# Softmax row sums taken from 64 ones columns of the values operand, and division by Ln and Exp on ScalarE

### What is the reference?

```python
xn = layernorm(x)
qkv = xn @ qkv_w.T + qkv_b                 # 16 heads of 64
attn = softmax(q @ k.T / 8)                # 2048 x 2048 for each head
out = (attn @ v) @ proj_w.T + proj_b
# experts: 8, FF 4096, top 2 by the gate
h = gelu(xn @ w1[e] + b1[e])
ffn = sum_e comb[e] * (h @ w2[e] + b2[e])
y = x + out + ffn
```

### Which lines change?

The values operand gets 192 columns for each pair of heads: values of head 0, 64 ones, values of head 1. Each head multiplies with 128 neighbouring columns, so one PSUM bank holds 64 rows of the product and 64 rows that all hold the sums. ScalarE takes Ln of the sums and then Exp of the negative, for each head, and four steps later VectorE multiplies the product rows, from PSUM, with that reciprocal. The copies out of PSUM, the VectorE reciprocal and split, and the two selh matmuls go. Three table sets are loaded by instructions of the program: sqrt, natural_log_exp_and_others, gelu. Buffers move in the arena, and the ones are written by 16 memsets in place of one.

```diff
-    v_sb = at("v_sb", [128, 16 * 16 * 65], BF16, 0)
+    v_sb = at("v_sb", [128, 16 * HP * 192], BF16, 0)
...
+            c0 = (kt * HP + p) * 192 + h * 64
             t = mm(tmax(ev, v_ready, bfree(ab)) if kt == 0 else [ev],
-                   bank(ab)[0:65, :],
-                   v_sb[:, (kt * 16 + 2 * p + h) * 65:(kt * 16 + 2 * p + h) * 65 + 65],
+                   bank(ab), v_sb[:, c0:c0 + 128],
                    pt[sl][:, :], start=(kt == 0), stop=(kt == 15), inc=True)
...
-                e1 = act(tmax(t, oU_free[i], ln_all), oU[i][h * 64:(h + 1) * 64, :],
-                         bank(ab)[0:64, :], AF.Identity)
-                e2 = act(tmax(t, ss_free[i], t_ss[i]), ssum[i][h * 32:h * 32 + 1, :],
-                         bank(ab)[64:65, :], AF.Identity)
-                bdone(ab, e1, e2)
-                av_ev[h] = tmax(e1, e2)
-                if h == 1:
-                    norm(p, qc, i)
+                norm(p, qc, h, t)
...
-    def norm(p, qc, i):
-        evs = tmax(av_ev[0], av_ev[1])
-        t1 = dve(tmax(evs, sr_free[i], ln_all), lambda e: e.reciprocal(srec[i][:, :], ssum[i][:, :]))
-        ss_free[i] = t1
-        t2 = dve([t1], lambda e: e.tensor_copy(srhi[i][:, :], srec[i][:, :]))
-        t3 = dve([t2], lambda e: e.tensor_tensor(srlo[i][:, :], srec[i][:, :],
-                                                 srhi[i][:, :], ALU.subtract))
+    def norm(p, qc, h, t):
+        ab = AVB[h]
+        lo = slice(h * 64, (h + 1) * 64)
+        ot = slice(64 - h * 64, 128 - h * 64)
+        t1 = act(tmax(t, ls_free[h], ln_all), lnS[lo, :], bank(ab)[ot, :], AF.Ln)
+        t2 = act(tmax(t1, rc_free[h]), rec[lo, :], lnS[lo, :], AF.Exp, scale=-1.0)
+        ls_free[h] = t2
 
         def fin():
-            ab = AVB[1]
-            mm(tmax(t3, bfree(ab)), bank(ab), selh[:, :], srhi[i][:, :],
-               start=True, stop=False)
-            t = mm([], bank(ab), selh[:, :], srlo[i][:, :], start=False, stop=True,
-                   inc=True)
-            sr_free[i] = t
-            t4 = dve(tmax(t, evs, ao_free),
-                     lambda e, o=aoutT[:, p * 2048 + qc * QC:p * 2048 + (qc + 1) * QC]:
-                     e.tensor_tensor(o, oU[i][:, :], bank(ab), ALU.mult))
-            bdone(ab, t4)
-            oU_free[i] = t4
-            ao_tok.append(t4)
+            t3 = dve(tmax(t2, t1, t, ao_free),
+                     lambda e, o=aoutT[lo, p * 2048 + qc * QC:p * 2048 + (qc + 1) * QC]:
+                     e.tensor_tensor(o, bank(ab)[lo, :], rec[lo, :], ALU.mult))
+            bdone(ab, t3)
+            rc_free[h] = t3
+            ao_tok.append(t3)
 
-        norm_later.append(fin)
+        norm_later.append((st["j"] + 4, fin))
 
+    b.emit("scalar", [], lambda e: e.preload_act_table_set("natural_log_exp_and_others"))
...
-                    if norm_later and h == 0 and kt == 10:
-                        norm_later.pop(0)()
+                    if norm_later and st["j"] >= norm_later[0][0]:
+                        norm_later.pop(0)[1]()
```

More of the change, by code:

```diff
@@ L118, in build_program @@
     d_sel = nc.dram_tensor("sel", [8, 1024], BF16, kind="ExternalInput").ap()
-    d_selh = nc.dram_tensor("selh", [33, 128], BF16, kind="ExternalInput").ap()
     d_iota = nc.dram_tensor("iota8", [128, 8], F32, kind="ExternalInput").ap()
@@ L126, in build_program @@
     sel = nc.alloc_sbuf_tensor("sel_sb", [8, 1024], BF16)
-    selh = nc.alloc_sbuf_tensor("selh_sb", [33, 128], BF16)
     iota8 = nc.alloc_sbuf_tensor("iota8_sb", [128, 8], F32)
@@ L151, in at @@
         return nc.alloc_sbuf_tensor_at(name, shape, dtype, offset=abase + off)
-    v_sb = at("v_sb", [128, 16 * 16 * 65], BF16, 0)
-    qT = [at(f"qT{i}", [128, S], BF16, 33280 + i * 8192) for i in range(2)]
-    kT = [at(f"kT{i}", [128, S], BF16, 37376 + i * 8192) for i in range(2)]
-    qx = [[at(f"qx{i}{h}", [65, S], BF16, 49664 + i * 16384 + h * 8192)
+    v_sb = at("v_sb", [128, 16 * HP * 192], BF16, 0)
+    qT = [at(f"qT{i}", [128, S], BF16, 49152 + i * 8192) for i in range(2)]
+    kT = [at(f"kT{i}", [128, S], BF16, 53248 + i * 8192) for i in range(2)]
+    qx = [[at(f"qx{i}{h}", [65, S], BF16, 65536 + i * 16384 + h * 8192)
            for h in range(2)] for i in range(2)]
-    kx = [[at(f"kx{i}{h}", [65, S], BF16, 53760 + i * 16384 + h * 8192)
+    kx = [[at(f"kx{i}{h}", [65, S], BF16, 69632 + i * 16384 + h * 8192)
            for h in range(2)] for i in range(2)]
[L160 to L166, removed]
+    pt = [at(f"pt{i}", [128, QC], BF16, 98304 + i * 1024) for i in range(NPT)]
+    lnS = at("lnS", [128, QC], F32, 106496)
+    rec = at("rec", [128, QC], F32, 108544)
+    wqk = [[at(f"wqk{i}{u}", [128, 1024], BF16, 114688 + i * 4096 + u * 2048)
             for u in range(2)] for i in range(2)]
     b2f32 = at("b2f32", [8, 1024], F32, 151552)
-    xin = [at(f"xin{i}", [128, 1024], F32, 49664 + i * 4096) for i in range(NT)]
+    xin = [at(f"xin{i}", [128, 1024], F32, 49152 + i * 4096) for i in range(NT)]
     wvbf = at("wvbf", [128, 8192], BF16, 126976)
@@ L272, in build_program @@
             dma_in([], qkvb[:, :], d_qkvb)
-            dma_in([], selh[:, :], d_selh)
             dma_in([], sel[:, :], d_sel)
@@ L295, in build_program @@
     t_eps = dve([], lambda e: e.memset(epscol[:, :], 1e-5))
-    v_ap = v_sb[:, :].rearrange("p (k h c) -> p k h c", k=16, c=65)
-    t_vones = dve([], lambda e, a=v_ap[:, :, :, 64:65]: e.memset(a, 1.0))
+    v_ap = v_sb[:, :].rearrange("p (k g b c) -> p k g b c", k=16, b=3, c=64)
+    t_vones = tmax(*(dve([], lambda e, a=v_ap[:, kt, :, 1, :]: e.memset(a, 1.0))
+                     for kt in range(4)))
     xnT_r = xnT[:, :].rearrange("p (d t) -> p d t", d=ND)
@@ L340, in ln_norm @@
             bdone(bk, ln_tok[tt])
+    b.emit("scalar", [], lambda e: e.preload_act_table_set("sqrt_and_others"))
     sd0 = ln_stats(0)
@@ L357, in build_program @@
                 for h in range(2)] for i in range(2)]
-    t_ss = [dve([ln_all], lambda e, a=ssum[i][:, :]: e.memset(a, 1.0))
-            for i in range(2)]
+    t_vones = tmax(t_vones, *(dve([ln_all], lambda e, a=v_ap[:, kt, :, 1, :]: e.memset(a, 1.0))
+                              for kt in range(4, 16)))
     qk_free = [None, None]
@@ L482, in one @@
             if dt == ND - 1:
-                ev = act(tmax(tk, t_vones), v_ap[:, tt, nh * 8:(nh + 1) * 8, 0:64],
-                         bank(bk).rearrange("p (h c) -> p h c", h=8), AF.Identity)
+                ev = act([tk], v_ap[:, tt, nh * 4:(nh + 1) * 4, 0:3:2, :],
+                         bank(bk).rearrange("p (g h c) -> p g h c", g=4, h=2), AF.Identity)
                 bdone(bk, ev)
@@ L555, in build_program @@
     later = []
-    oU_free = [None, None]
-    ss_free = [None, None]
-    sr_free = [None, None]
+    ls_free = [None, None]
+    rc_free = [None, None]
     ao_tok = []
-    av_ev = {}
     last = {}
@@ L586, in av @@
             if kt == 15:
-                i = qc % 2
-                e1 = act(tmax(t, oU_free[i], ln_all), oU[i][h * 64:(h + 1) * 64, :],
-                         bank(ab)[0:64, :], AF.Identity)
-                e2 = act(tmax(t, ss_free[i], t_ss[i]), ssum[i][h * 32:h * 32 + 1, :],
-                         bank(ab)[64:65, :], AF.Identity)
-                bdone(ab, e1, e2)
-                av_ev[h] = tmax(e1, e2)
-                if h == 1:
-                    norm(p, qc, i)
+                norm(p, qc, h, t)
@@ L639, in build_program @@
             combT_ready = comb_rows(t_cb)
-    v_ready = tmax(*v_evacs)
+    v_ready = tmax(t_vones, *v_evacs)
     ao_free = tmax(v_ready, *xtok_free)
@@ L669, in build_program @@
     while norm_later:
-        norm_later.pop(0)()
+        norm_later.pop(0)[1]()
     aoutT_ready = tmax(*ao_tok)
     attn_done = tmax(aoutT_ready, last["av"])
+    b.emit("scalar", [], lambda e: e.preload_act_table_set("gelu_and_others"))
     pj_tok = [stream([attn_done], projbf[:, k * 1024:(k + 1) * 1024],
@@ L939, in _host_prep @@
         selc[e_, e_ * 128:(e_ + 1) * 128] = 1
-    selh = np.zeros((33, 128), dtype=ml_dtypes.bfloat16)
-    selh[0, 0:64] = 1
-    selh[32, 64:128] = 1
     iota8 = np.ascontiguousarray(
@@ L948, in _host_prep @@
                 gateb=gatebbc, b1r=b1rr, bv=bvr, ident=ident, sel=selc,
-                selh=selh, iota8=iota8)
+                iota8=iota8)
 def kernel(**inputs):
```

### Where does the old version spend its time?

One profiled execution on the slowest core, in us unless ns is written; L12 is line 12 of the kernel. 1 busy time (PEld: TensorE's weight loads), 2 busy tenths in 40 slices (PEclk: granted clock), 3 DMA queues, 4 the chain that ended last, 5 costly groups with the idle time before them and its releaser, 6 DMA issues.

```text
span 5395.2 us, 58998 instructions; the slowest of 8 cores (5360.3 to 5395.2 us)
## 1 busy us (share of the span) xinstructions
PE 4765.5 (88%) x20927; PEld 2004.8 (37%) x21328; DVE 1879.2 (35%) x2829; ACT 1502.5 (28%) x2394; POOL 19.5 (0%) x40
## 2 busy tenths in 40 slices
PE   4878777788799999989999999889899999999997
PEld 2322222222244444434444444334344444444443
DVE  5766667753112222222213222222222222222223
ACT  2456565656330211203030211112030212212030
POOL 0000000000000000000000000000000000000000
PEclk8988888867899999999999999899999999999998
DMA  4000000000144444444444444544443444444444
GB/s 100 13 12 12 12 12 1 9 9 1 47 141 137 140 141 139 144 146 144 122 138 141 141 145 140 175 134 148 144 145 118 140 144 144 141 142 150 130 141 156
DMA packets 162472, 585.06 MB, mean 108 GB/s; under 512 B 19196, under 2 KB 19324, under 8 KB 162188
## 3 DMA queue, kind: packets, MB, share of 16 engines
q1 hardware_dynamic: 157004, 566.58, 32.5%
q0 software_dynamic: 5184, 14.68, 1.2%
HBM read 570.70 MB, written 8.39 MB: 107 GB/s over the span
## 4 chain that ended last, share of the span: by engine, by line
PE 73%; DMA 15%; DVE 7%; issue 3%; ACT 2%; SPq 0%; another core or an unknown queue 0%; DVEq 0%; ACTq 0%; POOL 0%; POOLq 0%
PE pg L233 72%; DMA stg<-w 14%; DVE srec L603 2%; DVE mqp L436 1%; DVE w2bf L226 1%; DVE w1bf L226 1%; DMA y<-fout 1%; ACT pt L246 1%; ACT ssum L246 1%; PE pg L239 0%; DMA xin<-x 0%; DMA stg<-proj 0%; DVE ysc L845 0%; DVE srhi L605 0%; SPq L218 0%
## 5 line engine op out<-in xcount | busy, mean ns | idle before, releaser
L233 PE MATMUL pg<-xnT,w1bf 128*128 128x512 bf16 x8027 | 1830.4, 388 | 193.1 <-DVE w1bf L226 179.8
L233 PE MATMUL pg<-h_sb,w2bf 128*128 128x512 bf16 x8028 | 1779.7, 381 | 48.0 <-DVE ysc L845 38.9
L246 ACT ACTIVATE h_sb<-pg,b1r_sb 128x512 bf16<-128x512 f32 x1024 | 703.7, 687 | 2427.8 <-PE pg L233 2335.0
L233 PEld LDWEIGHTS pg<-xnT,w1bf 128*128 128x128 bf16 x8192 | 814.9, 100 | 1206.3 <-issue 286.1
L233 PEld LDWEIGHTS pg<-h_sb,w2bf 128*128 128x128 bf16 x8192 | 801.2, 98 | 1023.0 <-issue 74.5
L226 DVE CAST w1bf<-stg 128x1024 bf16<-128x1024 f32 x512 | 355.0, 693 | 1368.2 <-DMA stg<-w 1368.2
L436 DVE TENSOR_REDUCE mqp<-pg 128x1 f32<-128x512 f32 x1024 | 659.3, 685 | 327.9 <-PE pg L233 325.6
L226 DVE CAST w2bf<-stg 128x1024 bf16<-128x1024 f32 x512 | 355.2, 694 | 1020.6 <-DMA stg<-w 1020.6
L246 ACT ACTIVATE pt<-pg 128x512 bf16<-128x512 f32 x1024 | 576.2, 596 | 416.4 <-PE pg L233 401.3
L233 PE MATMUL pg<-qx,kx 65*128 65x512 bf16 x1024 | 449.3, 439 | 56.2 <-ACT pt L246 48.0
L233 PE MATMUL pg<-pt,v_sb 128*65 128x512 bf16 x1024 | 452.5, 442 | 11.4 <-ACT pt L246 5.3
(11 more groups left out here) (76 smaller groups left out, 638.0 us busy)
## 6 DMA issues: line engine op xcount, KB each, us to landing
stg<-w SPq DMA_DIRECT2D x1024, 512.0 KB, 4.0
xin<-x SPq DMA_DIRECT2D x16, 512.0 KB, 17.5
fxr<-x SPq DMA_DIRECT2D x16, 512.0 KB, 4.7
y<-fout POOLq DMA_DIRECT2D x16, 512.0 KB, 5.4
wqk<-wqk POOLq DMA_DIRECT2D x16, 256.0 KB, 7.1
kx<-kT SPq DMA_DIRECT2D x16, 256.0 KB, 5.0
qx<-qT SPq DMA_DIRECT2D x16, 256.0 KB, 5.4
stg<-proj SPq DMA_DIRECT2D x8, 512.0 KB, 4.5
```

The source lines that it names most:

```text
L233: e.matmul(o, l, r, start=s, stop=t),
L246: e.activation(o, i, f, bias=bi, scale=sc, accum_out=a),
```

### How fast was the old version?

| | us |
|---|---|
| median of 3 runs | 5392.62 (5390.16 to 5561.82) |
| the profiled execution's own time | 5397.2 |
| its span, slowest core | 5395.2 |
| PE / DVE / ACT busy in the span | 4765.5 / 1879.2 / 1502.5 |
| 700 to 850 us: PE / DVE / ACT busy of 150 | 117.31 / 102.73 / 89.61, granted clock 0.85 |
| 1150 to 1300 us (last pair): the same | 125.71 / 81.24 / 82.78, granted clock 0.63 |
| ACT oU<-pg 64x512, x64 | 37.5, mean 585 ns |
| ACT ssum<-pg 1x512, x64 | 37.8, mean 590 ns |
| ACT ACT_TABLE_LOAD, x3 | 3.8, mean 1283 ns |

### Did it help?

The edit saved 3.7% of the run time.

The changed kernel takes 0.9625 of the time before (95% interval 0.9603 to 0.9646): some 5190 us against 5392.62 us, 202 us less. The profiled execution took 5187.74 us. Its four timed runs have a median of 5301.14 us, but two of them were disturbed by a lower clock on one die; the ratio leaves those out.

A forecast was written before the change was run, and what follows sets the result against it. TensorE was taken to set the pace where the change acts. Over 28 blocks, 4.4 us of stop plus about 2.5 us of lost clock gave about 193 us off 5392.62, so 5200 us, range 5145 to 5265.

The forecast's parts named there:

- VectorE nearly full: On VectorE, two products in place of one add 0.68 us per block, about offset by the spreading matmuls that go.
- 4.4 us of stop: At each block's end, TensorE's wait behind VectorE's reciprocal and split, 4.36 us in the profile, would go.
- 2.5 us of lost clock: After each block's stop TensorE's clock stays at 0.50 for 4 to 9 us; about 2.5 us per block would be regained.
- its four blocks like the others: Seventh pair of heads: its blocks counted among 28 equal ones, each gaining 4.4 plus about 2.5 us.
- Ln and Exp cost as much as the two copies: On ScalarE, four instructions per block stay, Ln and Exp for two copies, at about the same 0.59 us each.
- halving the partitions saved nothing: On VectorE, each of two products on 64 partitions was taken at the same 0.68 us as one on 128.
- The way to slower: ScalarE switching tables between Exp and Ln: 64 normalizations, two 1.283 us loads each, 164 us; about 5480 us; slower had chance 0.05.
- the last pair and the tail: Eighth pair of heads and what follows attention: would give a few us.
- extra memsets: Additional memsets: would take back the few us from the last pair and the tail.
- the experts unchanged: Expert stage: would not change, so no gain was counted there.

### Why was the prediction right?

The forecast was 5200 us, in a range of 5145 to 5265; about 5190 us were measured.

**The main cause.** The time came from VectorE's reciprocal and split, which at the end of each block of 512 queries stood in one piece (3.35 + 0.42 + 0.68 us) ahead of the row-maximum reductions that free TensorE's PSUM banks. With that chain put back into the changed kernel, for nothing, the six first pairs of heads took 901.7 us, against 751.3 without it and 896.6 in the kernel before. With the chain cut to 16 columns in the kernel before, and nothing else of the change, they took 763.7 us: 132.9 of the 145.3 us that the change gained there. In these six pairs the other parts of the change (no copies, no spreading matmuls, 128 columns of values) have at most the remaining 12 us.

**It was the place, not the amount, of VectorE's work.** Cut into ten pieces and spread over the block, more of the same work (172.5 us of VectorE's time against 142.3) cost the six pairs 20 us in place of 150 us (771.3 and 901.7 us), and the whole kernel some 38 us in place of 175. With pieces of 0.54 us TensorE waited at most 1.3 us for the row maxima, and its mean clock was 0.94; with the chain in one place it waited up to 6.1 us, and its clock was 0.85. The forecast called VectorE nearly full; it was busy for 611.8 of 897.1 us in the six pairs before, and its total was not the limit.

**Stop and clock.** The forecast counted 4.4 us of stop and 2.5 us of lost clock for a block. Over the 24 blocks of the first six pairs, TensorE's idle time fell by 89.0 us (3.7 per block) and its busy time by 56.5 us. Of the latter, the 48 spreading matmuls that went are about 10 us, at 15 matmuls in 3 us; the rest is the clock, about 2.0 per block. So both terms were there, each somewhat too large: 6.05 us per block in all, not 6.9. Part of the stop remains as other waits: in the six pairs TensorE still waits 22.5 us for the row-maximum reductions (119.0 before, at most 0.7 us at a time) and 48.8 us for ScalarE's Exp (40.7 before). At the block's end that was read, Ln and Exp hold up the next score matmul for 1.11 us.

**The seventh pair gave more than was counted.** The forecast took its four blocks like the others, some 28 us; it gained 43.8 us. In this pair TensorE has no q and k projections to do. Before, it ran at a mean granted clock of 0.61 there, after at 0.79, and its last 60 us at 1.00 but for one dip. The chain alone doesn't account for all of this. With the chain cut to 16 columns in the kernel before, the pair still took 155.7 us (median of cores, 136.2 to 163.8), against 129.6 with the change: in the slowest core's trace TensorE's idle time there was 9.0 us (26.5 before), but its mean clock was 0.55. With the chain back in the changed kernel it took 157.5 us, and with the chain in pieces 145.1. So taking the chain away alone gave 17.7 us and the other parts alone 15.9, and both together 10 us more than the sum. Which of the other parts lets the clock rise there was not tried.

**What ScalarE and the product cost.** The forecast had Ln and Exp cost as much as the two copies. They took 592 and 628 ns against 585 and 590, and ScalarE was busy for 535.3 us in the six pairs before and after. The products took 688 ns on 64 partitions against 679 on 128 (medians), so halving the partitions saved nothing, as was assumed.

**The way to slower did not come.** Had ScalarE switched tables between Exp and Ln, 128 loads would have shown. The trace has three in all, one of 1283 ns for each table set that the program loads:

```profile
L337 ACT ACT_TABLE_LOAD x1 | 1.3, 1283 | 1.1 <-PEq L101 1.1
L606 ACT ACT_TABLE_LOAD x1 | 1.3, 1283 | 0.0
L656 ACT ACT_TABLE_LOAD x1 | 1.3, 1283 | 0.0
```

The Trainium skill, in "ScalarE: Activation LUTs", section "Table sets: the hidden batching unit", says that the set natural_log_exp_and_others holds both functions, so that ln and then exp need one load. The trace agrees: one load of that set serves all 1024 score exponentials and the 64 pairs of Ln and Exp.

**What the forecast had as nothing.** It had the last pair and the tail give a few us, and extra memsets take them back. The last pair gave 1.4 us, and from the last Exp to the first expert matmul 7.0 us went, since the last block's reciprocal, split and spreading no longer stand ahead of the projection; the stage with the memsets took as long as before (211.1 against 211.3 us). It had the experts unchanged. Their code is, but they took 17.8 us less (0.5% of the stage) as a median of cores, 3881.8 us against 3899.6. With the chain cut to 16 columns in the kernel before, they took 3903.1 us; in the two kernels that put VectorE work back into the changed one, 3888.0 and 3890.5 us. Their cause stays open.

**How far the number was luck.** By stages the 24 blocks gave 20 us less than counted, the seventh pair 16 us more, the last pair and the tail 8 us and the experts 18 us that were not counted. So the mechanism was right, and the total is as near to the forecast as it is partly because these errors offset.

### What carries over to other kernels?

Where a fast engine is fed through a few buffers that a second engine frees, look for the longest single stretch of other work in that second engine's queue, not only for its total: 4.45 us in one place cost 6.3 us per block, and 5.4 us in ten pieces cost 0.8 us (both in the first six pairs). When a stop of TensorE shows in a timeline, read the granted clock behind it as well; here the slow matmuls after the stop were about a third of its price. If such work cannot go to another engine, spreading it in the program keeps most of the gain: here it cost the whole kernel some 38 us in place of 175.

### What did the runs show of the hardware?

**The clock can stay low while TensorE is busy throughout.** In the first six pairs of the kernel before it was back at full speed 4 to 9 us after most stops of 4 us and more, and 22 us after the last one. In the seventh pair of the kernel before with its chain cut to 16 columns, it was 0.50 in all fourteen stretches of 10 us from 985.4 to 1125.4 us, with TensorE busy for 8.1 to 10.0 us of each. Three of them:

```profile
1075.40:1085.40 10.00, 10.00 (x27) 2.33 (x27) 5.61 (x10) 4.78 (x8) 0.00 (x0) 0.50 0.00 0
1085.40:1095.40 10.00, 10.00 (x26) 2.43 (x24) 6.16 (x10) 5.84 (x10) 0.00 (x0) 0.50 0.00 0
1095.40:1105.40 10.00, 10.00 (x27) 2.31 (x26) 5.63 (x9) 4.79 (x9) 0.00 (x0) 0.50 0.01 2
```

The changed kernel has such a stretch at the start of the pair and then runs at full speed with more idle time:

```profile
993.10:1003.10 10.00, 10.00 (x27) 2.13 (x25) 5.97 (x10) 4.80 (x9) 0.00 (x0) 0.50 0.00 0
...
1043.10:1053.10 10.00, 8.48 (x39) 2.89 (x38) 9.49 (x15) 6.63 (x14) 0.00 (x0) 1.00 0.01 2
```

27 matmuls in 10 us against 39: here a busy share of 100% said nothing of the pace. What brings the clock back up there was not found.

**VectorE's reciprocal costs by the column, and far more than a copy.** On 33 partitions it took 245 ns for 16 columns, 537 ns for 64 and 3345 ns for 512 (means), 6.1 to 6.3 ns for each further column, where the cast of the same 33x512 took 0.42 us and the subtract 0.68 us.
